# Cross attentions with products with the values issued for six steps at a time, and product-key queries ahead of the first wait

## The edit

In every cross attention the products with the values are issued twice per batch instead of four times, each time for two groups of heads (six steps): for the second half of the batch before after step 1, for the first half after step 7. There are eight buffers of exponentials instead of six and three of values instead of four, so values are loaded two batches ahead instead of three. In the product keys, TensorE reads the normalised rows in place (VectorE's copy of a group is gone), and makes two unit products and the next group's queries ahead of its wait for the group's first mixture; the queries used to follow the second mixture. ScalarE's copies of the queries move from after head 1 of the fourth batch to four places in the first two.

```diff
         STEPS, PAIRS = 12, H // 2
 
         PAIR_AT = {0: 0, 1: 1, 3: 2, 4: 3, 6: 4, 7: 5, 9: 6, 10: 7}
-        PROBS = 2 * KC
+        PROBS, VALUES = 2 * KC + 2, RING - 1
...
-            vals = [arena.take(KN, KC, H, VW) for _ in range(RING)]
+            vals = [arena.take(KN, KC, H, VW) for _ in range(VALUES)]
...
                 def load_values(b, r):
                     for rows in VALUE_ROWS:
-                        sp.dma_start(vals[r][rows].rearrange("p c h w -> p (c h w)"), values[kv, b, rows]).then_inc(at_maxrow[r], 16)
+                        sp.dma_start(vals[b % VALUES][rows].rearrange("p c h w -> p (c h w)"), values[kv, b, rows]).then_inc(at_maxrow[r], 16)
...
-                    if has(b, 3):
-                        at_least(sp, at_pv, (n0 + b) * STEPS if has(b, -1) else 0)
-                        load_values(b + 3, place(3))
+                    if b > 0 and has(b, 2):
+                        sp.wait_ge(at_pv, (n0 + b) * STEPS)
+                        load_values(b + 2, place(2))
...
-                def weigh(b, r, j):
+                def weigh(b, j):
 
                     m = (n0 + b) * STEPS + j * KC
                     pe.wait_ge(at_probs, m + KC)
                     for c in range(KC):
                         for g in range(4):
-                            mm = pe.matmul(ps[32 * g:32 * g + VW, SUMS, j * T:(j + 1) * T], vals[r][:, c, 4 * j + g, :],
-                                           probs[(j * KC + c) % PROBS][:, g * T:(g + 1) * T], start=(c == 0), stop=(c == KC - 1))
+                            mm = pe.matmul(ps[32 * g:32 * g + VW, SUMS, j * T:(j + 1) * T], vals[b % VALUES][:, c, 4 * j + g, :],
+                                           probs[(b * STEPS + j * KC + c) % PROBS][:, g * T:(g + 1) * T], start=(c == 0), stop=(c == KC - 1))
                         mm.then_inc(at_pv, 1)
...
-                        if k == KC - 1 and has(b, -1):
-                            weigh(b - 1, prev, STEPS // KC - 1)
-                        elif k % KC == KC - 1 and k >= KC:
-                            if k == 2 * KC - 1:
-                                at_least(pe, o_copied, o0 + b)
-                            weigh(b, here, k // KC - 1)
+                        if k == 1 and has(b, -1):
+                            for j in (2, 3):
+                                weigh(b - 1, j)
+                        if k == 2 * KC + 1:
+                            at_least(pe, o_copied, o0 + b)
+                            for j in (0, 1):
+                                weigh(b, j)
...
-                weigh(B - 1, (B - 1) % RING, STEPS // KC - 1)
+                for j in (2, 3):
+                    weigh(B - 1, j)
...
@@ -1075,7 +1077,7 @@
                         m = (n0 + b) * STEPS + k
                         at_least(act, at_pv, m + 1 - PROBS)
                         act.wait_ge(at_scores, m + 1)
-                        act.activation(probs[k % PROBS], ps[0:KN, 4 + k % 2, 0:GT], ACT.Exp, scale=scale).then_inc(at_probs, 1)
+                        act.activation(probs[(b * STEPS + k) % PROBS], ps[0:KN, 4 + k % 2, 0:GT], ACT.Exp, scale=scale).then_inc(at_probs, 1)
...
+            def rows(g):
+                return xn_t[:, :, g * GT:(g + 1) * GT]
+
             def tensor(pe):
                 pe.wait_ge(early[1], weights.ready)
+                pe.wait_ge(ln_evac, turned)
 
                 def queries(g):
-                    pe.wait_ge(pk_group, g + 1)
                     for c in range(4):
                         if c < 2:
                             at_least(pe, pk_silu, g * GB)
                         else:
                             pe.wait_ge(pk_qc, g * 4 + c - 1)
                         for d in range(DC):
-                            mm = pe.matmul(ps[:, TURN_BANK + c % 2, 0:GT], wq[:, d, c * 128:(c + 1) * 128], group_t[:, d, :], start=(d == 0), stop=(d == DC - 1))
+                            mm = pe.matmul(ps[:, TURN_BANK + c % 2, 0:GT], wq[:, d, c * 128:(c + 1) * 128], rows(g)[:, d, :], start=(d == 0), stop=(d == DC - 1))
                         mm.then_inc(pk_q, 1)
...
+                def units(g, q):
+                    n = g * GB + q
+                    bank = 6 + q % 2
+                    if q < 2 and g > 0:
+                        norm.evacuated(pe, (g - 1) * GB + 2 + q)
+                    at_least(pe, pk_added, n - 1)
+                    for f in range(FC):
+                        pe.matmul(ps[0:T, bank, 0:D], hid[:, f, q * T:(q + 1) * T], wd[:, f, :], start=(f == 0), stop=False)
+
                 def out(g, q):
                     n = g * GB + q
                     bank = 6 + q % 2
-                    at_least(pe, pk_added, n - 1)
-                    for f in range(FC):
-                        pe.matmul(ps[0:T, bank, 0:D], hid[:, f, q * T:(q + 1) * T], wd[:, f, :], start=(f == 0), stop=False)
                     pe.wait_ge(pk_mixed, n + 1)
                     if q == 0:
                         pe.wait_ge(pk_silu, n + 4)
-                    if q == 2 and g < G - 1:
-                        pe.wait_ge(pk_qc, (g + 2) * 4)
+                        if g < G - 1:
+                            pe.wait_ge(pk_qc, (g + 2) * 4)
                     if q == GB - 1 and g < G - 1:
                         pe.wait_ge(pk_simc, (g + 2) * GB)
                     at_least(pe, pk_turnc, n * 2)
...
                     more = not isinstance(g, int) or g < G - 1
+                    for q in range(2):
+                        units(g, q)
+                    if more:
+                        queries(g + 1)
                     for q in range(GB):
                         if q == GB - 1 and more:
                             similarities(g + 1)
-                        if q < 2 and g > 0:
-                            norm.evacuated(pe, (g - 1) * GB + 2 + q)
+                        if q >= 2:
+                            units(g, q)
                         out(g, q)
-                        if q == 1 and more:
-                            queries(g + 1)
...
-                            mm = pe.matmul(ps[0:T, EMB_BANK[q] + e, :], group_t[:, d, q * T:(q + 1) * T], de[:, d, e * 512:(e + 1) * 512],
+                            mm = pe.matmul(ps[0:T, EMB_BANK[q] + e, :], rows(g)[:, d, q * T:(q + 1) * T], de[:, d, e * 512:(e + 1) * 512],
...
-                def queries(g):
+                def query(g, c):
                     at_least(act, pk_sim, g * GB)
-                    for c in range(4):
-                        act.wait_ge(pk_q, g * 4 + c + 1)
-                        act.activation(q_t[:, c, :], ps[:, TURN_BANK + c % 2, 0:GT], ACT.Copy).then_inc(pk_qc, 1)
+                    act.wait_ge(pk_q, g * 4 + c + 1)
+                    act.activation(q_t[:, c, :], ps[:, TURN_BANK + c % 2, 0:GT], ACT.Copy).then_inc(pk_qc, 1)
...
-                            if q == 3 and hd == 1 and more:
-                                queries(g + 1)
+                            if (q, hd) in COPIED and more:
+                                query(g + 1, COPIED.index((q, hd)))
...
-
-                def stream(g):
-                    at_least(dve, pk_emb, g * GB)
-                    dve.tensor_copy(group_t, xn_t[:, :, g * GT:(g + 1) * GT]).then_inc(pk_group, 1)
-
-                dve.wait_ge(ln_evac, turned)
-                stream(0)
...
                     activations(2)
                     for q in range(GB):
                         weigh(q)
-                        if q == 1 and (not isinstance(g, int) or g < G - 1):
-                            stream(g + 1)
```

More of the change, by code:

```diff
@@ L2077, in relu_stage @@
             stage(sync, gpsimd, scalar, vector, tensor)
-        pk_group, pk_q, pk_qc = sem("pk_group"), sem("pk_q"), sem("pk_qc")
+        pk_q, pk_qc = sem("pk_q"), sem("pk_qc")
         pk_h, pk_gate, pk_act = sem("pk_h"), sem("pk_gate"), sem("pk_act")
@@ L2096, in product_key_stage @@
             de, ue, bcols, row = weights.de, weights.ue, weights.bcols, weights.row
-            group_t = arena.take(128, DC, GT)
             q_t = wlow.take(128, 4, GT)
@@ L2119, in product_key_stage @@
             EXPS = GB + 1
+            COPIED = ((0, 2), (0, 3), (1, 0), (1, 1))
             SHIFTED = 6 * GB
@@ L2180, in step @@
                             for d in range(DC):
-                                mm = pe.matmul(ps[:, 2 * (f % 2) + q, 0:GT], w[:, d, f * 128:(f + 1) * 128], group_t[:, d, :],
+                                mm = pe.matmul(ps[:, 2 * (f % 2) + q, 0:GT], w[:, d, f * 128:(f + 1) * 128], rows(g)[:, d, :],
                                                start=(d == 0), stop=(d == DC - 1))
@@ L2299, in step @@
                     turned(g * GB + GB - 1)
-                queries(0)
+                for c in range(4):
+                    query(0, c)
                 similarities(0)
```

## The computation

```python
# every cross attention (16 heads of 16), here that of layer 3
energy = jnp.einsum('bhqd,bhkd->bhqk', q, k) * scale
energy = jnp.where(mask == 0, neg_inf, energy)        # only layer 3 has masks
attention = jax.nn.softmax(energy, axis=-1)
out = jnp.einsum('bhqk,bhkd->bhqd', attention, v)
return out.transpose(0, 2, 1, 3).reshape(b, -1, D_MODEL) @ Wo.T + bo

# the feed-forward part of layer 2: product keys
q = (hidden_states @ Wq).reshape(b, t, 2, H, RET // 2)
sim = jnp.einsum('btphn,hkpn->pbthk', q, keys)
sc, ix = jax.lax.top_k(sim, KPH)
...
scores, pk = jax.lax.top_k(all_sc, KPH)
idx = jnp.take_along_axis(all_ix, pk, axis=-1)
w = jnp.einsum('btd,bthkd->bthk', hidden_states, down_embed[idx])
w = jax.nn.silu(w) * jax.nn.softmax(scores, axis=-1)
experts_states = jnp.einsum('bthk,bthkd->btd', w, up_embed[idx])
mlp = jax.nn.silu(hidden_states @ Wg + bg) * (hidden_states @ Wu + bu) @ Wd + bd
return mlp + experts_states
```

## Baseline

| what | value |
|---|---|
| time before, median of 2 runs | 2993.7 us (2990.73 to 2996.67) |
| profiled execution: its time, its span | 2993.17 us, 2991.4 us |
| busy share of the span: PE, DVE, ACT, POOL | 87%, 60%, 44%, 36% |
| stretch 750 to 800 us (a cross attention): PE, DVE, ACT busy; clock | 49.37, 41.85, 34.13 us; 1.00 |
| products with the values that start in that stretch (L996) | 436 |
| stretch 2350 to 2400 us (the masked cross attention): PE, DVE, ACT busy | 50.00, 43.71, 30.13 us |
| mean of one product with the values (L996) | 263 ns |
| longest of the PE waits for POOL (L2167) in 1750 to 2230 us | 13.2 us |
| PE's first queries (L2140) waiting for the copy by DVE (L2344), once | 6.2 us |

### One profiled run, no edit

One profiled execution on the slowest core, in us unless ns is written; L12 is line 12 of the kernel. 1 busy time (PEld: TensorE's weight loads), 2 busy tenths in 40 slices (PEclk: granted clock), 3 DMA queues, 4 the chain that ended last, 5 costly groups with the idle time before them and its releaser, 6 DMA issues. The chain is left out here.

```text
span 2991.4 us, 57049 instructions
## 1 busy us (share of the span) xinstructions
PE 2594.2 (87%) x21112; PEld 2029.1 (68%) x21112; DVE 1783.7 (60%) x3897; ACT 1314.9 (44%) x2656; POOL 1086.5 (36%) x1335
## 2 busy tenths in 40 slices
PE   8999599987997999869699898777968994899995
PEld 8999377884875666536377664544545873899994
DVE  5555687136864333258487436786667874566665
ACT  4444266314662111147466433344333662455552
POOL 3444311003111222257612222543353112677772
PEclk9999699997997999989799999888978996899997
DMA  8888765336640000053475300000008643455663
GB/s 236 237 246 241 200 169 155 117 109 185 172 143 16 1 1 0 18 163 75 125 189 158 115 0 1 1 0 1 1 28 218 178 119 120 169 201 214 214 218 107
DMA packets 153095, 363.52 MB, mean 122 GB/s; under 512 B 26496, under 2 KB 110336, under 8 KB 137136
## 3 DMA queue, kind: packets, MB, share of 16 engines
q1 hardware_dynamic: 141120, 275.13, 32.4%
q0 software_dynamic: 11760, 85.51, 8.1%
HBM read 271.43 MB, written 88.67 MB: 120 GB/s over the span
## 5 line engine op out<-in xcount | busy, mean ns | idle before, releaser
L1078 ACT ACTIVATE arena<-ps 125x448 f32<-125x448 f32 x768 | 405.2, 545 | 323.0 <-PE ps L986 319.6
L1112 DVE TENSOR_REDUCE arena<-ps 112x2 f32<-112x750 f32 x384 | 348.6, 931 | 83.1 <-PE ps L970 79.9
L468 POOL TENSOR_SCALAR ln_var<-ln_mv 112x1 f32<-112x1 f32 x144 | 35.4, 246 | 764.6 <-DVE ln_mv L462 762.2
L2750 PE MATMUL ps<-moe_x_r,moe_w_r 128*128 128x256 f32 x2016 | 255.8, 288 | 4.3 <-DVE arena L2903 2.9
L986 PEld LDWEIGHTS ps<-arena,wreg 98*125 98x125 bf16 x2304 | 214.9, 142 | 62.3 <-issue 19.4
L2750 PEld LDWEIGHTS ps<-moe_x_r,moe_w_r 128*128 128x128 f32 x2016 | 249.4, 194 | 8.0 <-DVE arena L2903 2.8
L970 PE MATMUL ps<-wreg,arena 96*112 96x375 bf16 x768 | 217.6, 372 | 29.9 <-DMA arena<-query_parts 16.6
L986 PE MATMUL ps<-arena,wreg 98*125 98x112 bf16 x2304 | 236.5, 227 | 4.9 <-ACT arena L1078 2.9
L996 PE MATMUL ps<-arena 125*17 125x112 f32 x6144 | 199.8, 263 | 0.6 <-ACT arena L1078 0.6
L2316 POOL TENSOR_TENSOR arena<-arena 112x1024 f32<-112x1024 f32 x64 | 121.0, 1904 | 198.3 <-DVE arena L2439 155.1
L395 POOL TENSOR_TENSOR arena<-arena 128x375 bf16<-128x375 f32 x128 | 113.7, 911 | 186.4 <-ACT arena L338 186.4
(11 more groups left out here) (345 smaller groups left out, 5691.3 us busy)
## 6 DMA issues: line engine op xcount, KB each, us to landing
wreg<-key_parts SPq DMA_DIRECT2D x288, 187.5 KB, 3.9
key_parts<-arena SPq DMA_DIRECT2D x128, 281.2 KB, 4.0
arena<-query_parts SPq DMA_DIRECT2D x108, 224.0 KB, 4.6
values<-arena SPq DMA_DIRECT2D x64, 357.0 KB
arena<-values SPq DMA_DIRECT2D x64, 357.0 KB
arena<-key_parts SPq DMA_DIRECT2D x96, 187.5 KB, 3.9
query_parts<-arena SPq DMA_DIRECT2D x40, 336.0 KB, 2.5
wreg<-in_e_w SPq DMA_DIRECT2D x16, 704.0 KB, 5.4
```

Of the source, the lines that this page charges most:

```text
L1078: act.activation(probs[k % PROBS], ps[0:KN, 4 + k % 2, 0:GT], ACT.Exp, scale=scale).then_inc(at_probs, 1)
L1112: dve.tensor_reduce(negmax[r % 2][:, 2 * p:2 * p + 2], ps[0:T, 2 * (p % 2):2 * (p % 2) + 2, 0:S2], AX.X, ALU.max, negate=True).then_inc(at ...
L2750: mm = pe.matmul(ps[:, f % 4, q * BS:(q + 1) * BS], w_r[wp][:, q, c, f * 128:(f + 1) * 128], x_r[u][xp][:, c, :], start=(n == 0 and c == 0 ...
```

## Measured

Run time went up by 1.6%.

The kernel after takes 3045.2 us (median of 2 runs, 3043.82 to 3046.55) against 2993.7 us: ratio 1.0162, 95% interval 1.0144 to 1.0181. It is slower by about 50 us.

A forecast was written before the change was run, and what follows sets the result against it. TensorE was taken to set the pace in the cross attentions and to wait for GpSimd's first mixture in the product keys. Savings of 25 + 10 + 3 = 38 us gave 2956 us, 2930 to 2982 eight times in ten.

The forecast's parts named there:

- two blocks instead of four save 0.64 us of switching a batch: Cross attentions: two of four switches per batch go, 0.64 us; not all comes through, estimated 0.4 us a batch, 25 us.
- The way to slower that was named: Cross attentions: six-step stretches wait 0.5 us each, 1.0 us a batch, plus 23 us; product keys lose 7 us; 3024 us.
- Three buffers of values suffice: Cross attentions: three value buffers should do, since a load still leads its use by over one batch.
- Product keys, 13 us less: Product keys: 10 us from the ends of three groups and 3 us from the start.
- 3 were forecast: Start of the product keys, 6.2 us behind VectorE's copy: may give 3 us.
- 3.5 were forecast: Product keys, group's end: TensorE began transposes late after GpSimd's last mixture; some 3.5 us in each of three groups, 10 us.
- the earlier copies of the queries on ScalarE as balanced: Product keys: ScalarE's earlier query copies can hold up exponentials, taken as balanced by those no longer held up later.
- the 0.32 us worked out ahead: Cross attentions: cost of one switch into and out of a block with the values, about 0.32 us.

## Afterwards

### Why the prediction was wrong

**The main cause.** The new places of the blocks with the values put 1.27 us of TensorE in front of two small pieces of work that other engines' programs need next: the transposes of the row maxima (step 2, behind the block that follows step 1) and the scores of step 8 (behind the block that follows step 7). A batch went from 10.75 to 12.21 us in the first two cross attentions, from 11.01 to 12.21 in the third and from 12.74 to 13.62 in the masked one. The four together grew by 66.9 us, the product keys gave 16.7 back, and the kernel grew by 1.6%. With the same two long blocks placed one step later a batch of the first two took 10.74 us, and the kernel 0.5% less than the one before the change. With the blocks left where the change put them, but the maxima's transposes and ScalarE's copy of the turned rows moved ahead, it took 10.92 us. So 1.29 of the 1.46 us lost come from this order; the other 0.17 us stay open.

**Step that failed: that two blocks instead of four save 0.64 us of switching a batch and that waits for VectorE eat only a third of it, leaving 0.4 us a batch, 25 us less in all.** The attentions took 66.9 us more. The switching itself was sized about right. Four blocks cost 4 x 0.85 = 3.4 us a batch; two cost 1.27 us each, with 0.24 us before them and 0.12 us after, 2.9 us together: 0.5 us saved. The Trainium skill, "TensorEngine Tiling (Array Packing)", section "Tiling Modes", says that changing the tiling mode drains TensorE; the trace fits it, since the short block started 0.32 us after scores where a pair started 0.22 us after them, though no run shows that a drain is the reason. But the gaps of the new order, 2.0 us a batch where the old one had 0.25, are four times the saving. The prediction took those waits from averages, VectorE busy 9.3 of 11.1 us a batch (436 products in 50 us, at 96 to a batch, make it 9.2 of 11.0; the steady batch took 10.75). The averages could not show them: VectorE and ScalarE became less busy, and idled while TensorE waited for them.

**The way to slower that was named had the direction, but half the size and another mechanism.** It feared that pairs without a block between them would outrun VectorE or ScalarE, for 1.0 us of waits a batch, and that the product keys would lose 7 us, 3024 us in all. There were 2.0 us of waits, the product keys gained, and the kernel took 3045 us. The run with the blocks one step later has the same six-step stretches without a block and no loss against before, so bunching is not what cost the time. The cost is a queue: ready work behind work that waits. VectorE's program has the splitting of the maxima ahead of the reduction of the second pair, and stood 1.49 us at the former while that pair was ready; TensorE later waited 0.62 us for that reduction. ScalarE's program has the exponential of step 8 ahead of the copy of the turned rows, and stood 1.55 us at the former; the projection waited 0.54 us for the copy. The Trainium skill, "PSUM — Partial Sum Buffer", section "Engine vs sequencer instructions", says that the queues of ScalarE and VectorE are strict first in, first out; the trace agrees, with ready work behind waits of 1.5 us. Moving only the copy ahead gave 11.57 us a batch, moving only the transposes 11.56, both 10.92: 0.64 + 0.65 = 1.29, two separate waits. In the third attention the transposes gave back only 0.23 us and in the masked one 0.56; why they differ was not tried.

**Also not foreseen: in the unmasked attentions there was nothing to win by merging.** Even at good places the long blocks left the batch at 10.74 us (11.00 in the third), the same as before the change. The old short blocks stood behind steps 2, 5, 8 and 11, just the steps without a pair. There TensorE has only 0.22 us of scores, while the two banks of scores are still with ScalarE. Without a block behind step 11 the next scores came 0.62 us later, a gap of 0.40 us. This is read from the trace; no run tested it by itself. In the masked attention a batch with the long blocks at the good places took 12.43 us against 12.74, so there the merging did pay.

**Three buffers of values suffice: right.** With the blocks back at their old places and the new buffers kept, a batch took 10.75 us, and the kernel 0.8% less than the one before (interval 0.5 to 1.1%), the same within the intervals as with the product-key part alone.

**Product keys, 13 us less: the sum about right, one term by another road.** The traces of the seven kernels with this part give 13 to 17 us, the kernel after 16.7, and the product-key part alone ran at 0.9946 (0.9929 to 0.9964) of the kernel before. The following is read from the kernel after. The first queries start 0.1 us after the last normalised rows instead of 5.8 us after them; 2.7 us of that are left at the first mixture, 3 were forecast. From group to group, by the transposes of the first mixture, it is 98.7 (97.9 in the last) instead of 102.3 us, 3.6 us less, 3.5 were forecast. But the forecast put these at the end of a group, where TensorE had started the last transposes 3.95 us after the mixture was ready. That lag only fell to 3.16 us in the first two groups and rose to 4.84 us in the third, so this step failed although its sum came out. The timeline after shows the second group (L2344 is the mixture, L2154 the similarities, L2164 the unit product, L2178 the transposes):

```profile
2030.19 1.75 PE L2178 MATMUL ps<-ident,h 112*128 112x112 f32 x8 [4.13 <-POOL h L2344]
2040.96 0.99 PE L2178 MATMUL ps<-ident,h 112*128 112x112 f32 x8 [2.39 <-POOL h L2344]
2052.08 0.98 PE L2178 MATMUL ps<-ident,h 112*128 112x112 f32 x8 [0.21 <-POOL h L2344]
2057.67 3.73 PE L2154 MATMUL ps<-wreg,wlow 128*112 128x128 f32 x32
2059.17 2.36 POOL L2344 TENSOR_TENSOR h<-arena,h 112x1024 f32<-112x1024 f32 x1 [7.15 <-DVE arena L2452]
2061.24 3.62 PE L2164 MATMUL ps<-wreg,arena 128*112 128x256 f32 x16
2064.69 0.93 PE L2178 MATMUL ps<-ident,h 112*128 112x112 f32 x8
```

The similarities and the unit product still stand between the third and the last mixture. What shrank are the distances from the first to the second and from there to the third mixture: 10.8 and 11.1 us instead of 12.5 and 15.5, as TensorE is now ready ahead of GpSimd at each of the first three mixtures, where before, in these groups, it was only at the first. From the last transposes of one of these two groups to the first of the next it takes 64.2 instead of 61.8 us. The prediction took the earlier copies of the queries on ScalarE as balanced, and they lie in that stretch: one of them has ScalarE wait 5.7 us for TensorE in the group from 2030 to 2129 us, where before the two waits at the copies made 2.4 us. The stretch into the last group, which copies no queries for another, takes 61.8 us as before, but there TensorE began later after the mixture (4.84 us), so this doesn't settle it. That the copies make the longer stretch was not tried.

### What to carry to other kernels

Before a long run of work is moved in an in-order stream, list what stood between its old and its new place, and for each piece the next thing that another engine's program does with it. Here two blocks stood one step too early, ahead of the transposes of the maxima and the scores of step 8, and that cost 1.3 us a batch. Busy shares did not warn of this: those of TensorE, VectorE and ScalarE all fell. And short work in a stream may be there to fill a round trip of two buffers: taking it out gives back the switch and opens the gap, as the trace here suggests.

### What the runs showed of the hardware

A block of 48 products with four column groups held TensorE 1.27 us and one of 24 held it 0.70 us, so 24 more cost 0.57 us, and a short block holds 0.13 us beyond that. With the 0.10 us before and the 0.05 us after it, entering and leaving a block cost some 0.28 us, a little under the 0.32 us worked out ahead. After a wait the stream also restarted slower: the projection took 0.95 us from its start to the next scores in the kernel where it had waited, and 0.86 us in those where it had not.
